# A new order of steps in a two-layer attention and expert kernel on one core

**Profile.** The page is one execution under the profiler, slowest core; times in us unless marked ns, Lnnn a source line. Parts: engine busy times, 40 slices in busy tenths (PEclk is TensorE's granted clock), DMA queues, the critical chain, the costliest instruction groups (busy, mean ns, idle before and its releaser), DMA issues.

```text
span 2309.7 us, 27632 instructions
## 1 busy us (share of the span) xinstructions
PE 2017.4 (87%) x8784; PEld 926.5 (40%) x8784; DVE 1554.9 (67%) x2384; ACT 1648.1 (71%) x1742; POOL 619.6 (27%) x508
## 2 busy tenths in 40 slices
PE   6778889898898988677799899899898998999999
PEld 2223333343433333233344444444444443444456
DVE  5666666666656566676777877877777778776443
ACT  3356566565666566578789898988898888889932
POOL 1202222222231313111124133232231331422335
PEclk8678989898989899878899999999999999999999
DMA  4211332333232423121145254344453452544656
GB/s 132 73 62 51 102 105 83 106 96 107 83 123 79 125 69 94 32 66 43 39 146 177 78 173 130 117 147 127 132 166 96 137 172 84 178 118 141 180 163 204
DMA packets 153485, 262.03 MB, mean 113 GB/s; under 512 B 14912, under 2 KB 48576, under 8 KB 153344
## 3 DMA queue, kind: packets, MB, share of 16 engines
q1 hardware_dynamic: 152048, 259.07, 36.8%
q10 hardware_dynamic: 1296, 1.20, 0.2%
HBM read 241.73 MB, written 21.89 MB: 114 GB/s over the span
## 4 chain that ended last, share of the span: by engine, by line
PE 62%; DVE 18%; ACT 10%; issue 8%; DMA 1%; POOL 1%; SPq 0%; DVEq 0%; ACTq 0%; POOLq 0%
PE ps L864 13%; PE ps L791 9%; PE ps L854 8%; PE ps L762 8%; DVE mx L1166 7%; PE ps L856 6%; PE ps L855 6%; PE ps L732 5%; DVE sil L1269 2%; ACT pr L956 2%; DVE pr L1195 2%; ACT sil L1027 2%; PE ps L775 1%; ACT pr L962 1%; ACT L886 1%
## 5 line engine op out<-in xcount | busy, mean ns | idle before, releaser
L1166 DVE TENSOR_REDUCE mx<-ps 128x2 f32<-128x1024 f32 x512 | 625.6, 1222 | 304.4 <-PE ps L762 300.8
L639 POOL TENSOR_TENSOR sil<-sil,wbr 128x512 f32<-128x512 f32 x384 | 488.3, 1293 | 649.8 <-ACT sil L1027 355.6
L854 PE MATMUL ps<-hhi,wl 128*128 128x512 f32 x832 | 488.7, 587 | 56.8 <-DVE kst L1147 23.1
L864 PE MATMUL ps<-sil,wl 128*128 128x512 f32 x832 | 455.9, 630 | 2.3 <-DVE sil L1269 0.8
L1269 DVE TENSOR_TENSOR sil<-sil,ps 128x512 f32<-128x512 f32 x416 | 284.3, 683 | 204.4 <-PE ps L856 200.5
L954 ACT ACTIVATE pr<-ps 128x1024 f32<-128x1024 f32 x256 | 262.0, 1023 | 223.5 <-PE ps L768 222.5
L762 PE MATMUL ps<-kst,qst 32*128 32x512 f32 x1024 | 278.2, 537 | 158.2 <-DVE mx L1166 64.9
L1027 ACT ACTIVATE sil<-ps 128x512 f32<-128x512 f32 x416 | 248.9, 599 | 152.6 <-PE ps L856 144.2
L856 PE MATMUL ps<-hhi,wl 128*128 128x512 f32 x832 | 337.4, 406 | 0.0
L855 PE MATMUL ps<-hlo,wl 128*128 128x512 f32 x832 | 336.1, 404 | 0.0
L1195 DVE SCALAR_TENSOR_TENSOR pr<-pr,ps 128x1024 f32<-128x1024 f32 x256 | 310.1, 1211 | 29.1 <-ACT pr L956 28.8
(11 more groups left out here) (161 smaller groups left out, 1641.7 us busy)
## 6 DMA issues: line engine op xcount, KB each, us to landing
wl<-wsc SPq DMA_DIRECT2D x416, 320.0 KB, 3.0
wbr<-w_rows SPq DMA_DIRECT2D x320, 256.0 KB, 3.7
wsc<-sil SPq DMA_DIRECT2D x52, 256.0 KB, 3.6
sil<-in_ffg SPq DMA_DIRECT2D x13, 256.0 KB, 3.2
wsc<-in_ffd SPq DMA_DIRECT2D x13, 256.0 KB, 4.0
sil<-in_ffu SPq DMA_DIRECT2D x13, 256.0 KB, 3.7
pr<-in_xT SPq DMA_DIRECT2D x8, 256.0 KB, 2.6
xa<-in_xT SPq DMA_DIRECT2D x8, 256.0 KB, 3.3
```

The lines of the kernel that those rows point to most:

```text
L639: nc.gpsimd.tensor_tensor(v, v, wbr[:, e % WBR, :], ALU.mult).then_inc(S["t_r"], 1)
L854: mm(m, w[0], hhi[:, p % 2, :], start=True, stop=False)
L864: mm(ps[:, B_ACC, :], wl[:, n % RING, 4, :].bitcast(F32), sil[:, sil_slot(n), :], start=(c == 0), stop=(c == CHUNKS[layer(p)] - 1)).then_i ...
L1166: ve.tensor_reduce(mx[:, n // PAIRS % 2, q, j:j + 2], ps[:, B_S:B_S + 2, :], AX.X, ALU.max).then_inc(S["s_red"], 1)
```

**Timings so far.**

| | before |
|---|---|
| median of three runs | 2308.83 us |
| the profiled execution's own time | 2311.57 us |
| its span | 2309.7 us |
| its mean granted TensorE clock | 0.932 |
| PE (TensorE) busy | 2017.4 us, 87% |
| PEld (weight loads) busy | 926.5 us, 40% |
| DVE (VectorE) busy | 1554.9 us, 67% |
| ACT (ScalarE) busy | 1648.1 us, 71% |
| POOL (GpSimd) busy | 619.6 us, 27% |
| of the chain of work that ended last: PE, DVE, ACT, issue | 62%, 18%, 10%, 8% |

**Computes.**

```python
h = layernorm(x) * (1 + ca) + sa                 # per image b: shift sa, scale ca, gate ga
q, k, v = split_heads(h @ Wqkv)                  # 16 heads, 8 channels each
s = (q @ k.T) * scale                            # 512 x 512 scores of each head
# layer 0: softmax(s * alpha + beta) * gamma, v enhanced by a small network
# layer 1: stablemax3: z = s - max(s); 1 / (1 - z*(1 - 0.5*z*(1 - z/3))), divided by its row sum
x = x + ga * (attn @ v @ Wout + bout)
h = layernorm(x) * (1 + cb) + sb
w = route(h @ router)                            # layer 0: top 2 of 8; layer 1: top 4 of 32
x = x + gb * (sum_e w[e] * (silu(h @ gate[e]) * (h @ up[e])) @ down[e]  + shared)  # shared: layer 1 only
```

**Patch.** The score sets of each window get a place each ("set0" to "set7") in place of a start and a step. In layer 0 the eighth set comes 0.008 of a window earlier; the others, and all in layer 1, stay. A ninth place (where `shift` begins, the step behind the last maximum) was start + 8 steps and is now the eighth set's place + 1.8 us. In layer 0 keys go from -0.35 to -0.62 of a window and queries from -0.2 to -0.474, which puts keys between the second and third set and queries between the fourth and fifth of the window before. Layer 0's 16 chunks are dealt 4, 4, 4, 4 to the four windows behind a phase's first, in place of 4, 5, 4, 3. The score sets of the first groups, one place of the routing in layer 1 and the up products of layer 0's last phase move slightly. No instruction is added or taken away.

```diff
-PLAN = [{"k": -0.35, "q": -0.2, "score": 0.24, "score_step": 0.092, "shift": 0.5, "pv": 3.421, ...
+PLAN = [{"k": -0.62, "q": -0.474, "set0": 0.24, "set1": 0.332, "set2": 0.424, "set3": 0.516, "set4": 0.608,
+         "set5": 0.7, "set6": 0.792, "set7": 0.876, "shift": 0.5, "pv": 3.421, ...
...
-        {"k": -0.607, "q": -0.5, "score": -0.4, "score_step": 0.115, ... "route5": 0.92, ...
+        {"k": -0.607, "q": -0.5, "set0": -0.4, "set1": -0.285, "set2": -0.17, "set3": -0.055, "set4": 0.06,
+         "set5": 0.175, "set6": 0.29, "set7": 0.405, ... "route5": 0.896, ...
...
-        {"score": 0.04, "score_step": 0.127},
-        {"gate": 0.252, "gate_step": 0.044, "up": 0.619, "up_step": 0.128, "weigh": 2.271, "down": 2.969},
+        {"score": 0.008, "score_step": 0.134},
+        {"gate": 0.252, "gate_step": 0.044, "up": 0.649, "up_step": 0.128, "weigh": 2.271,
+         "down": 2.969},
...
-SPLIT = [(4, 5, 4, 3), (10, 10, 9, 7)]
+SPLIT = [(4, 4, 4, 4), (10, 10, 9, 7)]
...
 def strips_at(g, u):
 
     w, d = window(g - LEAD)
-    z = PLAN[(g - LEAD) // HALF] if g - LEAD >= NG else PLAN[2]
-    return w + d * (z["score"] + z["score_step"] * u)
+    if g - LEAD < NG:
+        return w + d * (PLAN[2]["score"] + PLAN[2]["score_step"] * u)
+    return w + d * PLAN[(g - LEAD) // HALF]["set%d" % u] if u < PAIRS else strips_at(g, u - 1) + 1.8
```

More of the change, by code:

```diff
@@ L133, in window @@
     return LEN0 * HALF + GAP + LEN1 * (GROUPS + 1 - HALF) + 8.0 + LENT * (w - GROUPS - 1), LENT
[L138 to L146, removed]
-        {"score": 0.04, "score_step": 0.127},
-        {"gate": 0.252, "gate_step": 0.044, "up": 0.619, "up_step": 0.128, "weigh": 2.271, "down": 2.969},
-        {"gate": 0.049, "gate_step": 0.111, "up": 0.208, "up_step": 0.112, "weigh": 4.915, "down": 2.809}]
@@ L153 @@
-SPLIT = [(4, 5, 4, 3), (10, 10, 9, 7)]
+PLAN = [{"k": -0.62, "q": -0.474, "set0": 0.24, "set1": 0.332, "set2": 0.424, "set3": 0.516, "set4": 0.608,
+         "set5": 0.7, "set6": 0.792, "set7": 0.876, "shift": 0.5, "pv": 3.421, "out": 1.112, "out_tr": 1.159,
+         "v": 0.057, "a_tr": 0.2, "proj": 0.3, "mean": 0.433, "var": 0.586, "route": 0.754, "route_exp2": 1.25,
+         "route5": 1.29, "w_tr": 1.4, "gate": 0.01, "gate_step": 0.032, "up": 0.6, "up_step": 0.182,
+         "weigh": 3.0, "down": 2.8},
+        {"k": -0.607, "q": -0.5, "set0": -0.4, "set1": -0.285, "set2": -0.17, "set3": -0.055, "set4": 0.06,
+         "set5": 0.175, "set6": 0.29, "set7": 0.405, "shift": 0.5, "ln": 0.493, "ln_step": 0.128, "pv": 4.8,
+         "out": 0.963, "out_tr": 0.9, "v": 0.204, "a_tr": 0.103, "proj": 0.126, "mean": 0.317, "var": 0.514,
+         "route": 0.66, "route5": 0.896, "w_tr": 1.042, "mean0": -3.675, "var0": -3.356, "gate": 0.01,
+         "gate_step": 0.038, "up": 0.356, "up_step": 0.064, "weigh": 1.24, "down": 4.373},
+        {"score": 0.008, "score_step": 0.134},
+        {"gate": 0.252, "gate_step": 0.044, "up": 0.649, "up_step": 0.128, "weigh": 2.271,
+         "down": 2.969},
+        {"gate": 0.049, "gate_step": 0.111, "up": 0.208, "up_step": 0.112, "weigh": 4.915,
+         "down": 2.809}]
```

**Predicted.** The prediction took TensorE to bound the kernel in both layers, with its idle time left to win. From 2309 us, less 10 for keys and queries, plus 2 for the deal of chunks, it forecast 2301 us, range 2282 to 2316.

**Effect.** The edit cost 0.53% of the run time.

The kernel after the change takes 2321.45 us (median of 7 runs, 2317.69 to 2328.19) against 2309.3 us before (median of 7 runs, 2304.63 to 2313.89). The ratio is 1.0053, with a 95% interval of 1.0035 to 1.0072: it is slower by about 12 us. The profiled execution took 2317.69 us, with a span of 2315.9 us; it was the fastest of the seven, and the profiled one of before (2311.57 us) lay above its median, so the two traces differ by 6.2 us of span and not by 12.

A forecast was written before the change was run, and what follows sets the result against it.

The forecast's parts named there:

- Layer 1 is nearly the same order; the shift comes earlier but is needed a window later: 1 us either way: Layer 1: TensorE busy 275.09 of 300 us, nearly the same order; the earlier shift step changes 1 us either way.
- Keys and queries fill waits ahead of the third and fifth score sets, two waits of 0.4 us come back, net 10 us: Layer 0: keys fill 1.12 us, queries 0.42; two 0.4 us waits return; 0.35 us a window, 10 us gained over 30.
- Chunks dealt 4, 4, 4, 4 give back 2 us: Layer 0: some 3.5 us of products move from the third window to the next phase's first, losing perhaps 2 us.
- the strongest way to a slower end: Thinner second window halves, fuller first windows add waits; clock falls; 32 windows lose 0.3 us each: 2319 us; slower 0.22.

**Why the prediction was wrong.**

The forecast was 2301 us, 8 us less than before; the kernel took 12 us more. Its steps in turn.

**Layer 1 is nearly the same order; the shift comes earlier but is needed a window later: 1 us either way. This is the step that failed, and the main cause of the measured outcome.** The shift is a small VectorE step behind the last row maximum of a group, whose result TensorE then transposes. The place where it begins moved 2.2 us earlier in model time in layer 1 and 0.5 us in layer 0. I asked when its result is needed (far later) and not when its input is ready. TensorE's transpose of the shift came to stand ahead of the queries' product, and waits there for VectorE in every window. In the six phases of layer 1 that lost time (28.3 us together) that wait went from nothing to 15.9 us in 24 waits. In a window of theirs, the time from the keys' product to the next score set grew from 8.01 to 9.14 us: 0.55 us of waiting for the shift, 0.31 us of the queries' product then waiting for its PSUM bank, and a rest that no row names. With layer 1's shift alone put back, the kernel took 2290.74 us in place of 2321.45, and seven phases of layer 1 took 1105.5 us in place of 1134.0. With that place alone moved in the kernel before, it took 2340.26 us in place of 2307.79. With the transpose and the three small steps that use it put behind the queries again and VectorE's step left early, layer 1 was back at 1108.0 us; so the loss is not the early VectorE step but the transpose's place in TensorE's queue, where the trace shows the wait. For layer 0's shift the forecast had no term at all. There the same mistake costs 14.3 us by the profiles: with both shifts put back the kernel took 2270.65 us. The routing step's new place and a denser layer 0 were rivals for layer 1's loss. Both were still there in the kernel with layer 1's shift put back, whose layer 1 took 1105.5 us, as against 1106.1 us before the change: neither showed a cost.

**Keys and queries fill waits ahead of the third and fifth score sets, two waits of 0.4 us come back, net 10 us.** The picture of one window was right: 1.31 us of waiting became 0.26, and waits of 0.50 and 0.32 us appeared later in the window. The gain in idle time that I drew from it is not there: with keys and queries moved alone, layer 0's idle time was 94.3 us where it had been 90.7. Yet that kernel took 2277.66 us, 30 us less, three times what I said, and the gain goes with the clock: busy time in seven phases of layer 0 fell from 655.8 to 616.5 us with as many matmuls, and the granted clock rose from 0.89 to 0.95. I had sized waits alone; the sum had no term for the clock.

In the kernel before, TensorE fell to the low level of its clock (0.50, which is 1.2 of 2.4 GHz) at two fixed places in each phase of layer 0 from the third phase on, and more irregularly in the first two. The two of one phase, as stretches of 4 us (columns: stretch, length, busy time and count of PE, PEld, DVE, ACT and POOL, granted clock, DMA share, GB/s):

```profile
528.00:532.00 4.00, 1.88 (x12) 0.93 (x12) 2.67 (x6) 2.90 (x5) 0.00 (x0) 0.79 0.01 2
532.00:536.00 4.00, 4.00 (x19) 1.32 (x15) 2.42 (x2) 2.05 (x2) 0.00 (x0) 0.50 0.34 110
536.00:540.00 4.00, 4.00 (x15) 0.99 (x14) 1.85 (x3) 1.71 (x2) 2.76 (x3) 0.50 0.66 226
556.00:560.00 4.00, 2.38 (x18) 0.83 (x18) 2.81 (x4) 2.37 (x4) 1.72 (x2) 1.00 0.42 134
560.00:564.00 4.00, 3.68 (x19) 1.42 (x11) 2.24 (x2) 1.88 (x2) 0.00 (x0) 0.63 0.04 13
564.00:568.00 4.00, 4.00 (x18) 0.73 (x14) 1.82 (x2) 1.71 (x2) 0.00 (x0) 0.51 0.02 4
```

Ahead of both falls it was busy only 1.88 and 2.38 of 4 us, waiting between the first score sets of a window, and then it worked nearly without a gap at half speed. Not every such stretch ends in a fall: at 500 to 504 us it was busy 1.84 of 4 us, and the clock stayed at 1.00 there and in the next 4 us. After the change the first half of a window keeps keys and queries between the sets, and the clock holds at both places; the second as stretches:

```profile
538.00:542.00 4.00, 3.91 (x20) 2.35 (x18) 1.01 (x3) 3.24 (x5) 4.00 (x4) 1.00 0.28 84
542.00:546.00 4.00, 3.43 (x17) 1.07 (x20) 2.81 (x4) 3.05 (x5) 0.65 (x1) 1.00 0.43 136
546.00:550.00 4.00, 3.67 (x25) 1.41 (x21) 3.44 (x5) 2.72 (x4) 0.00 (x0) 1.00 0.04 12
```

One fall is left in this phase, at 506 to 514 us (clock 0.70 and 0.87), behind 4 us with 2.33 us busy; the transpose of the shift waits 1.73 us there.

The clock record of the two traces, summed over layer 0's seven phases, has 165 us at the low level before and 64 us after. From 300 us on, where the phases repeat, the granted clock of layer 0 was 0.92 before, 0.99 with keys and queries moved alone, 0.97 with the deal alone and 0.99 after the change. The Trainium skill, "TensorE: Matmul & The Clock Gate", section "A second HAM failure mode: psum-queue depth-cycling", tells of a bf16 kernel that cycled through PSUM banks and whose TensorE idled briefly between groups of matmuls so often that its clock went back and forth between the two levels. This f32 kernel's trace agrees: no single wait ahead of the two falls was longer than 2.08 us. That the fuller first half is what keeps the clock up is read from where the falls stood; no run took the idle time alone away. Idle time as a whole did not fall (90.7 us before, 94.3 us with keys and queries moved alone), so it would have to be where the waits stand and how long each is.

**Chunks dealt 4, 4, 4, 4 give back 2 us.** Wrong in sign. I gave the chunk that moves 3.5 us from no row; in the chain of the trace before its six matmuls of 0.23 us and a down product of 1.06 us make 2.4 us at the full clock. The deal alone took the kernel from 2309.85 to 2290.39 us, again with less busy time (25.9 us) at a higher clock (0.93 against 0.89) and somewhat more idle time. Why an even deal keeps the clock up was not looked into.

**The sum and the strongest way to a slower end.** Keys, queries, the deal and the small rest give 39 us (2309.85 to 2270.65); the two shifts take back 20 us (to 2290.74) and 31 us (to 2321.45). The slower end that I had named was a thinner second half of layer 0's windows with a lower clock; layer 0's clock rose, and the slower end came by another way.

**What to carry to other kernels.**

In a static order, a step has two dates: when its result is needed and when its input is ready. A step put ahead of the second stops its in-order engine and all that stands behind it, however late its result is wanted; here a transpose of 0.6 us, placed a few steps too early, cost 1 us a window. Where some parts of a change are worth 39 us and another takes more than that back, the net says little: run the parts. And where the granted clock is under 1 in a stretch, ask of a wait on TensorE two things: the idle time, and what the low clock may do to the work behind it.

**What the runs showed of the hardware.**

The granted clock gave more than the waits: layer 0's seven phases got 27.9 us shorter while TensorE's idle time in them grew by 13.6 us, as its busy time fell by 41.6 us at a clock of 0.96 in place of 0.89. Short waits, the longest 2.08 and 1.31 us, went ahead of two falls to 0.50. A stretch with as much idle time (1.84 of 4 us busy) saw no fall, so idle time in 4 us does not by itself tell where one comes.

TensorE kept its order: the queries' product, whose data were there, started only behind a transpose that waited 0.55 us for VectorE.
